# Layer 3 of a four-layer kernel: earlier first maxima and shared down product, earlier logarithms of the next batch's norm

### What is the reference?

```python
for each layer:
    xn = _layernorm(x)                 # (x - mean) / sqrt(var + eps)
    s = attn(xn)
    g = _silu(ffn(xn))
    x = x + s * g

def _L3_attn_ref(x, w_qkv, w_out, b_out):
    q, k, v = split(einsum('bnd,ed->bne', x, w_qkv), 3)      # 64 each
    sim = einsum('bid,bjd->bij', q, k) * 64 ** -0.5
    attn = softmax(where(causal, sim, -max), axis=-1)
    return einsum('bij,bjd->bid', attn, v) @ w_out.T + b_out

def _L3_ffn_ref(x, ...):                # 16 experts of 64, the best 2 of each token
    logits = flat @ router_w.T
    combine = softmax of the top 2 of (logits + router_bias), scattered
    hidden = silu(gate_all) * up_all
    out = einsum('nk,nkd->nd', combine, einsum('nke,ked->nkd', hidden, down_proj))
    sh_hidden = silu(flat @ sh_gate.T) * (flat @ sh_up.T)
    return out + sh_hidden @ sh_down.T
```

### What does the change do?

In layer 3's first half the first row block's maxima are taken on VectorE ahead of layer 2's last sum, and TensorE's down product of the shared expert moves from unit 2 to unit 1, ahead of the norm's centring of the second half. In batch 0's second half TensorE takes the variances of batch 1's layer 2 after unit 4 instead of 5, into the slow ring, and ScalarE does their logarithms and powers ahead of the last probabilities, not behind them; the table for the tanh is then loaded in an instruction of its own right behind the probabilities. VectorE's places for `N1` stay as they were.

```diff
-NEXT = {1: "N1", 3: "N1", 5: "N1", 7: "N1", 8: "N1"}
+NEXT = {1: "N1", 3: "N1", 4: "N1", 7: "N1", 8: "N1"}
...
 # TensorE, variance(l, g)
-                    mm(fresh("quick", "var", l, g)[:], mean[:],
+                    mm(fresh("slow" if l == 2 and now[1] else "quick", "var", l, g)[:], mean[:],
...
 # TensorE, layer3(g), unit i
-                        if i == 2:
+                        if i == 1 + g:
                             ff = fresh("slow", "ff", 3, g)
                             if g:
                                 growing.discard((now[1], "ff", 3, 0))
                         if g == 0 and i == 1:
+                            second(units[0])
                             norm(3, 1)
...
-                        if i >= 2:
+                        if i >= 3 - g:
                             second(units[i - 2])
...
 # ScalarE, layer3(g), unit i
+                        if now[1] == 0 and g == 1 and i == 5:
+                            advance("N1")
                         now_at = i + g
                         if now_at % 2 == 0 and now_at // 2 < C:
                             probs(g * C + now_at // 2)
+                        if now[1] == 0 and g == 1 and i == 5:
+                            nc.scalar.preload_act_table_set(EXP_TANH)
...
-                        if now[1] == 0 and g == 1 and i in NEXT:
-                            advance(NEXT[i])
+                        if now[1] == 0 and g == 1 and i in (1, 3, 7, 8):
+                            advance("N1")
...
 # VectorE: maxima of layer3 becomes maxima3, outside of layer3
                     if g == 1:
                         now[0] = 3
                         inner3(0, 0, EP3)
+                        maxima3(0)
                         now[0] = 2
                     finish(2, g, hz[:], 0.25)
...
-                        if (i + g) % 2 == 0 and (i + g) // 2 < C:
-                            maxima(g * C + (i + g) // 2)
+                        if (i + g) % 2 == 0 and (i + g) // 2 < C and i + g:
+                            maxima3(g * C + (i + g) // 2)
...
-                        if now[1] == 0 and g == 1 and i in NEXT:
-                            advance(NEXT[i])
+                        if now[1] == 0 and g == 1 and i in (1, 3, 5, 7, 8):
+                            advance("N1")
```

More of the change, by code:

```diff
@@ L2409, in layer2_rec, with maxima3 @@
                         pass
+                def maxima3(n):
+                    halves = (n + 4) // 4
+                    for k in range(halves):
+                        keys = min(GT, (n + 1) * CT - k * GT)
+                        after(("s3", n, k))
+                        i = v.tensor_reduce(sm3[:, n, (3 if halves == 2 else 0) + k:][:, 0:1],
+                                            psum("s3", n, k)[:, 0:keys], AX.X, ALU.max, negate=True)
+                        i.then_inc(*step(*(("mx3", n) if halves == 1 else ())))
+                    if halves == 2:
+                        after()
+                        v.tensor_tensor(sm3[:, n, 0:1], sm3[:, n, 3:4], sm3[:, n, 4:5], ALU.min).then_inc(
+                            *step("mx3", n))
                 def inner3(g, i, k):
@@ L2519, in layer3 @@
                         routing[0] = route3(1)
[L2521 to L2532, removed]
                     def denominators():
@@ L2551, in layer3 @@
                             scaled_norm(3, 1)
-                        if (i + g) % 2 == 0 and (i + g) // 2 < C:
-                            maxima(g * C + (i + g) // 2)
+                        if (i + g) % 2 == 0 and (i + g) // 2 < C and i + g:
+                            maxima3(g * C + (i + g) // 2)
                         if g == 0 and i == len(units):
-                            maxima(C)
+                            maxima3(C)
                         if i == len(units) - 1 - g:
```

### What did one profiled run look like?

How to read it: one execution, slowest core, us unless ns; L and a number is a source line. 1 busy time by engine, 2 the same in 40 slices (tenths; PEclk the granted TensorE clock), 3 DMA queues, 4 the chain that set the end, 5 groups by cost and what they waited for, 6 DMA issues and landing times. The chain is left out here.

```text
span 618.3 us, 12003 instructions
## 1 busy us (share of the span) xinstructions
PE 581.7 (94%) x4059; PEld 372.6 (60%) x4059; DVE 394.0 (64%) x872; ACT 362.1 (59%) x842; POOL 241.8 (39%) x231
## 2 busy tenths in 40 slices
PE   9999989999999999899989999988989999999996
PEld 4554348987797676667657444444756766644442
DVE  2777645843456459577765697637866876555664
ACT  5447846365764534874796554454587479464532
POOL 2000750372570027685575231321357237433122
PEclk9999999999999999999999999989999999999999
DMA  7940424776675110000000401300000000130320
GB/s 238 351 190 2 132 60 140 223 219 174 181 224 151 48 32 27 10 2 19 17 2 5 137 1 33 123 1 18 2 2 1 3 1 2 37 102 1 91 66 17
DMA packets 36924, 47.65 MB, mean 77 GB/s; under 512 B 5088, under 2 KB 23264, under 8 KB 36352
## 3 DMA queue, kind: packets, MB, share of 16 engines
q1 hardware_dynamic: 33888, 39.66, 21.1%
q0 software_dynamic: 2976, 7.21, 3.9%
HBM read 37.55 MB, written 9.31 MB: 76 GB/s over the span
## 5 line engine op out<-in xcount | busy, mean ns | idle before, releaser
L1287 ACT ACTIVATE arena<-bank 128x512 f32<-128x512 f32 (+7 forms) x222 | 123.8, 562 | 86.4 <-PE bank L574 42.0
L574 PE MATMUL bank<-arena,w 128*64 128x128 f32 (+3 forms) x552 | 143.2, 414 | 2.1 <-POOL arena L2641 1.8
L1287 ACT ACTIVATE arena<-bank,arena 128x128 f32<-128x128 f32 (+1 forms) x244 | 87.7, 387 | 83.8 <-PE bank L574 28.6
L574 PE MATMUL bank<-arena 128*64 128x128 f32 (+7 forms) x840 | 96.3, 329 | 4.3 <-ACT arena L1287 3.4
L574 PE MATMUL bank<-xn_b,w 128*128 128x512 f32 (+1 forms) x196 | 94.1, 608 | 4.0 <-DVE arena L2414 2.6
L574 PEld LDWEIGHTS bank<-arena,w 128*64 128x64 f32 (+1 forms) x552 | 63.4, 162 | 36.2 <-issue 24.4
L574 PE MATMUL bank<-arena,work 128*128 128x128 f32 x624 | 81.8, 278 | 2.8 <-POOL arena L2700 1.3
L574 PEld LDWEIGHTS bank<-arena,work 128*128 128x128 f32 x624 | 75.7, 192 | 13.1 <-issue 12.2
L574 PEld LDWEIGHTS bank<-arena 128*64 128x64 f32 (+4 forms) x840 | 59.4, 160 | 39.0 <-ACT arena L1287 19.7
L574 PEld LDWEIGHTS bank<-xn_b,w 128*128 128x128 f32 (+1 forms) x196 | 33.8, 187 | 42.5 <-issue 21.2
L2626 POOL DMA_INDIRECT slots_in<-arena x32 | 33.1, 1035 | 66.3 <-DVE arena L2178 56.4
(11 more groups left out here) (225 smaller groups left out, 849.4 us busy)
## 6 DMA issues: line engine op xcount, KB each, us to landing
work<-in_ew SPq DMA_DIRECT2D x46, 256.0 KB, 3.9
w<-kept SPq DMA_DIRECT2D x32, 128.0 KB, 3.1
work<-kept SPq DMA_DIRECT2D x32, 128.0 KB, 3.0
slots_in<-work SPq DMA_DIRECT2D x2, 1472.0 KB, 18.3
arena<-in_eb SPq DMA_DIRECT2D x46, 64.0 KB, 3.9
arena<-slots_in SPq DMA_DIRECT2D x10, 256.0 KB, 4.1
slots_out<-arena POOLq DMA_DIRECT2D x10, 256.0 KB, 3.7
w_ew<-in_ew SPq DMA_DIRECT2D x1, 2048.0 KB, 12.2
```

Source lines behind the costliest of these rows:

```text
L574: return nc.tensor.matmul(o, lhsT, rhs, start=start, stop=stop, skip_group_check=True)
L1287: return nc.scalar.activation(o, i, f, bias=bias, scale=scale, **kw)
```

### What were the times without the change?

| | us |
|---|---|
| median of 3 runs (lowest, highest) | 619.45 (618.61, 620.96) |
| the profiled execution's own time | 620.07 |
| its span | 618.3 |
| TensorE busy (share of the span) | 581.7 (94%) |
| VectorE busy | 394.0 (64%) |
| ScalarE busy | 362.1 (59%) |
| GpSimd busy | 241.8 (39%) |
| TensorE's waits for ScalarE's results, longest group | 4.6 in 11 waits |

### Did it help?

New time over old: 0.9939, so faster.

| | before | after |
|---|---|---|
| median of 5 runs (lowest, highest), us | 619.30 (618.61, 620.96) | 615.96 (615.35, 616.75) |
| the profiled execution's own time, us | 620.07 | 615.78 |
| its span, us | 618.3 | 614.0 |
| TensorE busy, us | 581.7 | 577.7 |
| ScalarE, VectorE busy, us | 362.1, 394.0 | 362.4, 394.0 |

The kernel after is faster: the ratio is 0.9939 (95% interval 0.9922 to 0.9956), that is 2.7 to 4.8 us. A later comparison gave 0.9931 (0.9900 to 0.9961). The prediction was 615.0 us, in a range of 613.4 to 617.8.

The account below looks back on a forecast made before the run. The prediction took TensorE, busy for 94% of the span, as the bound. Gains of 1.4 us at the norm and 3.1 us at the logarithms summed to 4.5 us, little of it swallowed later: 615.0 us, range 613.4 to 617.8.

Parts of the forecast that it names:

- TensorE bounds the stretches, and only its gaps count: Where the change acts in layer 3, TensorE is busy for 94% of the span, so only closing its few gaps counts.
- The down product fills the two gaps of 0.7 us ahead of the norm, and all 1.4 us are won: Second half's norm, once per batch: the shared down product fills TensorE's wait for layer 2's sum; all 1.4 us count.
- Of 4.1 us lost at the logarithms 3.1 come back: Batch 0's last half: earlier logarithms let the tanh end at about 409, not 410.6; 3.1 of 4.1 us come back.
- Little is swallowed later: Behind both gains: little of the 4.5 us is lost later, as all engines of batch 1 start from the same products.
- The strongest way to the other side: Late logarithms hold the last probabilities about 2 us longer, transposes wait, layer 2 swallows the rest: about 620 us; no own chance.

### Why was the prediction nearly right, and where its steps missed?

The time was forecast as 615.0 us and measured as 615.96 (619.30 before, ratio 0.9939). The main cause of the gain is the place of the logarithms of the next batch's norm: with this part of the change alone the kernel took 617.30 us (ratio 0.9950, 0.9902 to 0.9998), and in its trace the stretch that holds them was 3.81 us shorter, 2.15 us of it in waits that are gone and 1.65 us in TensorE's clock. The rest comes from the early maxima together with the early down product, 0.76 us in each batch, less 0.57 us for a bank. Of the prediction's three terms the first had the right size and the wrong mechanism, the second took a fall of the clock for a wait, and the third, little lost later and counted as nothing, was off by 0.57 us. That the time came so near the forecast is in part luck.

- **TensorE bounds the stretches, and only its gaps count.** Held in part. ScalarE's and VectorE's busy times are the same in both profiles (362.1 and 362.4, 394.0 and 394.0 us), and TensorE's gaps moved. But a filled gap won nothing where another chain set the next wait, and 1.65 us lost in the profile before were not a gap but a lower clock.

- **The down product fills the two gaps of 0.7 us ahead of the norm, and all 1.4 us are won.** The size was right, 1.52 us in two batches, and the mechanism was not. With the down product moved alone the gap was filled and the next common point, the third row block's transposes, came no earlier (15.41 us behind the norm instead of 15.44): the wait there grew from 0.56 to 1.39 us. Up to that point it is not TensorE that ends last but ScalarE and VectorE: first maxima, probabilities, tanh, centring, and through two table loads to the probabilities of the third block. With the maxima early and the down product late the point came 0.37 us earlier, with both 0.76. The prediction had named the maxima only as a help to ScalarE's tanh; it should have followed what that tanh holds up to the next wait of TensorE.

- **Of 4.1 us lost at the logarithms 3.1 come back.** In the stretch that this term was reckoned on, from the start of TensorE's idle time to the next down product, 6.94 us became 3.69: 3.25 came back. Another 0.55 us came back just ahead of it, 3.80 in all between the two profiles. The gap ahead of the gate products shrank from 2.37 to 0.75 us (1 us had been forecast). Counted from the seventh row block's transposes, the moved variances put the tanh ahead of the logarithms only 1.2 us later and not 1.7, and the tanh behind them began 2.2 us earlier, where 1.6 had been reckoned. But the loss itself was not what the prediction took it for. Of the 4.1 us, 2.37 were the gap, and most of the rest was TensorE's clock: in the profile before, the two rows behind the gap take 2.96 and 1.76 us at a granted clock of 0.66 and 0.73, and with the early maxima and the early down product alone, behind the same gap of 2.36 us, 1.99 and 1.09 us at 1.00. So 2.15 us of the 3.80 are waits that the change removes, and 1.65 us are won only against an execution in which the clock fell; without that fall 1.6 us of this term would have come back and not 3.1, and that the size was nearly met is luck.

  The timed executions agree, each with its mean granted clock. Of 18 of the kernel before at 0.996 or more on one chip, eight stand at 0.996, as the profiled one does, with a median of 620.54 us, and ten at 0.998 or 0.999, with 619.18. Beside these ten, the logarithms' part alone has a median of 617.02 us in nine executions at 0.997 or more, 2.16 us less. On another chip the whole change has 615.13 us in five at 0.999 or 1.000, and the kernel before 618.29 in four at 0.998 or 0.999, 3.16 us apart. Where in a timed execution the clock fell is not shown.

- **Little is swallowed later.** This step failed, though not by much. With the down product ahead of the norm, `ff`, the bank in which the down products are summed, is taken from its ring of four one place earlier, and every later job of the batch gets another bank by this. The transpose of the sums with which batch 1's layer 2 begins falls on the bank of batch 0's last `ff`, which VectorE reads only after it has the last tanh. TensorE waits 1.63 us there. With that transpose put into the next bank the wait was gone, and the products behind it came 0.57 us earlier; the other 1.06 us are covered by waits that are there anyway.

- **The strongest way to the other side, logarithms that hold the last probabilities about 2 us longer.** It did not come. The probabilities began right behind the powers, 1.1 us later by the two profiles (404.78 instead of 403.67) and 1.4 us counted from the seventh row block's transposes, and TensorE's transposes did not wait for them.

The sum by the traces is 1.52 + 3.80 - 0.57 = 4.75 us, or 3.10 without the clock; the two spans differ by 4.3, as the profile after came to the change 0.42 us late, and the medians by 3.3. The forecast's 4.5 lies between 3.10 and 4.75 because what it left out partly cancels.

### What carries over to other kernels?

Work moved into a gap of the bounding engine wins only if the next wait behind it is not set by another engine; follow that other chain to the next wait first, as with the down product here, which alone won 0.03 us of 0.7. An allocation that moves in a rotating ring of banks gives every later job another predecessor: list what each job then waits for, at the boundary to the next batch above all. And a stretch that is slower than its twin behind a gap should be asked for its granted clock before all of the difference is put down to the wait.

### What did the runs show of the hardware?

TensorE's granted clock fell behind the gap of 2.37 us ahead of the gate products in two of the three traces that have it. These are the stretches of the rows behind the gap, in the kernel before (whose first line is the gap itself), with the down product moved alone, and with the early maxima and the early down product together but the logarithms late. The first two numbers of a line are its stretch and its length in us; the column that matters is PEclk, the third from the end, in parts of full speed (2.4 GHz; 0.5 is the lower level of 1.2 GHz, and values between are a mixture).

```profile
409.00:411.40 2.40, 0.08 (x1) 0.00 (x0) 1.38 (x2) 2.32 (x4) 0.00 (x0) 1.00 0.00 0
411.40:414.30 2.90, 2.85 (x4) 0.82 (x4) 1.38 (x2) 1.06 (x2) 1.26 (x1) 0.66 0.00 0
414.30:417.00 2.70, 2.70 (x20) 2.02 (x20) 1.03 (x3) 0.00 (x0) 1.27 (x1) 0.73 0.00 0
```

```profile
412.10:415.70 3.60, 3.54 (x6) 1.01 (x6) 1.38 (x3) 1.07 (x2) 1.27 (x1) 0.54 0.00 0
415.70:417.70 2.00, 2.00 (x19) 1.36 (x19) 1.03 (x3) 0.00 (x0) 1.08 (x1) 0.98 0.00 0
```

```profile
422.40:424.40 2.00, 1.95 (x6) 0.71 (x6) 0.72 (x2) 1.06 (x2) 1.20 (x1) 1.00 0.00 0
424.40:426.40 2.00, 2.00 (x21) 1.35 (x20) 1.69 (x4) 0.00 (x0) 0.61 (x2) 1.00 0.00 0
```

In the five traces in which the logarithms stand early this gap is 0.75 us, and behind it the clock stayed at 1.00. What the fall cost is the difference of equal stretches, 1.65 us in the kernel before and 1.66 us with the down product moved alone.

A change of ScalarE's tables cost the 1.28 us of its load and no more, where these rows show it: in the kernel after the logarithms start at 402.60, 0.01 us behind the load that began at 401.31, and that load began 0.02 us behind the end of the tanh. The Trainium skill, ScalarE: Activation LUTs, section "What ACT_TABLE_LOAD costs", gives 1283 ns for the load, and the trace agrees with that (1.28 us). The Trainium skill adds there some 1380 ns of drain for every switch to a different set, 2.66 us in all; in these rows there is no room for that, and the measurement decides.
